# One-hots of a counting phase with the 17 steps innermost and 16-bit operands, in a graph network kernel

**Trace summary.** The page is one execution under the profiler, slowest core; times in us unless marked ns, Lnnn a source line. Parts: engine busy times, 40 slices in busy tenths (PEclk is TensorE's granted clock), DMA queues, the critical chain, the costliest instruction groups (busy, mean ns, idle before and its releaser), DMA issues.

```text
span 7081.5 us, 128398 instructions
## 1 busy us (share of the span) xinstructions
PE 5857.1 (83%) x37821; PEld 3594.0 (51%) x37822; DVE 5481.0 (77%) x16478; ACT 1242.6 (18%) x2469; POOL 4720.9 (67%) x4568
## 2 busy tenths in 40 slices
PE   2784558669999399996999969997899969999498
PEld 2663224435555255553555535554555545555376
DVE  9888998889999788775887768776787767777534
ACT  0442444201111011111111111111111110101022
POOL 0887777167777567776777767776677767777500
PEclk9876789879999699997999979998899979999799
DMA  1221225323333233332333323333334333333332
GB/s 53 81 81 60 86 95 180 103 73 110 116 110 117 71 116 129 121 126 87 128 128 124 123 93 129 125 123 115 99 129 128 121 107 112 121 126 121 130 121 84
DMA packets 276619, 779.06 MB, mean 110 GB/s; under 512 B 107978, under 2 KB 156904, under 8 KB 231048
## 3 DMA queue, kind: packets, MB, share of 16 engines
q1 hardware_dynamic: 90824, 491.76, 18.1%
q0 software_dynamic: 145920, 249.73, 14.0%
q10 hardware_dynamic: 39744, 36.19, 2.0%
HBM read 409.09 MB, written 368.25 MB: 110 GB/s over the span
## 4 chain that ended last, share of the span: by engine, by line
POOL 28%; PE 27%; DVE 19%; issue 18%; DMA 6%; DVEq 2%; ACT 0%; POOLq 0%; SPq 0%
POOL edge_rows L649 26%; PE psum L817 17%; DMA edge_rows<-table,src_i 4%; PE psum L875 4%; DVE edge_rows L1531 4%; DVE hot_area L1481 3%; DVE hot_area L1425 2%; PE psum L866 2%; PE psum L881 2%; DVE hot_area L1428 2%; POOL R L649 2%; DVE region L1232 1%; DVE region L1161 1%; DVE edge_rows L1161 1%; DVEq L1420 1%
## 5 line engine op out<-in xcount | busy, mean ns | idle before, releaser
L817 PE MATMUL psum<-region,hot_area 128*128 128x384 bf16 (+1 forms) x27600 | 4559.2, 327 | 181.6 <-DVE hot_area L1481 125.7
L817 PEld LDWEIGHTS psum<-region,hot_area 128*128 128x128 bf16 x27600 | 2675.6, 97 | 2064.4 <-DVE hot_area L1481 183.6
L649 POOL DMA_INDIRECT edge_rows<-table,src_i x2990 | 2977.2, 996 | 1036.4 <-issue 907.1
L1481 DVE TENSOR_SCALAR hot_area<-ids_row,node_id 128x512 bf16<-128x512 int16 x6900 | 2335.1, 362 | 205.3 <-PE psum L817 197.5
L1531 DVE SCALAR_TENSOR_TENSOR edge_rows<-edge_rows,key 128x128 f32<-128x128 f32 x3680 | 1261.5, 343 | 538.7 <-DMA edge_rows<-table,src_i 533.0
L653 POOL DMA_INDIRECT payload_sorted<-sorted_sb,dst_i x782 | 868.3, 1110 | 403.8 <-issue 237.8
L1066 ACT ACTIVATE region<-psum 128x384 f32<-128x384 f32 (+1 forms) x1104 | 454.3, 499 | 2033.9 <-PE psum L817 2032.2
L649 POOL DMA_INDIRECT edge_rows<-wide_table,dst_i x598 | 688.1, 1151 | 182.2 <-issue 182.2
L855 PE MATMUL psum<-hot_area 128*128 128x400 bf16 x992 | 245.0, 403 | 229.3 <-DVE hot_area L1428 226.4
L1066 ACT ACT_TABLE_LOAD x110 | 141.1, 1283 | 1509.6 <-PE psum L817 1508.6
L1440 DVE TENSOR_TENSOR region<-region,psum 128x512 f32<-128x512 f32 (+1 forms) x336 | 205.7, 628 | 235.8 <-PE psum L875 233.7
(11 more groups left out here) (288 smaller groups left out, 3606.1 us busy)
## 6 DMA issues: line engine op xcount, KB each, us to landing
running_d<-edge_rows SPq DMA_DIRECT2D x230, 1088.0 KB
hot_area<-pair_counts SPq DMA_DIRECT2D x34, 1600.0 KB
running_s<-edge_rows SPq DMA_DIRECT2D x46, 1088.0 KB
edge_rows<-table,src_i POOLq DMA_INDIRECT x2990
ids_row<-fetched_ids_d ACTq DMA_DIRECT2D x230, 128.0 KB, 3.0
R<-pair_counts SPq DMA_DIRECT2D x16, 1600.0 KB, 6.7
H<-hi_rows SPq DMA_DIRECT2D x47, 544.0 KB
pair_counts<-R SPq DMA_DIRECT2D x13, 1600.0 KB
```

The costliest lines, as they stand in the source:

```text
L649: pool.indirect_dma_start(out=out_, out_offset=None, in_=table_, in_offset=bass.IndirectOffsetOnAxis(ap=index, axis=0)).then_inc(done, 16)
L817: last = nc.tensor.matmul(fetched_ps[s][j][:, 0:PARTS * width], node_hot[g][:, b, j * P:(j + 1) * P], parts[:, t, :, 0:width], start=t == ...
L1481: made = v.tensor_scalar(node_hot[g][:, b, 0:KP[s] * P], ids_row[s][:], node_id[:, t:t + 1], None, ALU.is_equal)
```

**Old kernel.**

| what | us |
|---|---|
| median of three runs | 7080.9 |
| profiled execution, its own time / its span | 7083.32 / 7081.5 |
| counting phase on VectorE (first one-hot to the next instruction, L1171) | 15.39 to 146.33 |
| VectorE busy from 60 to 100 us | 40.00 of 40.00 |
| TensorE busy from 60 to 100 us (granted clock 1.00) | 8.83 of 40.00 |
| TensorE's wait for the one-hots, 46 waits | 104.3 |
| GpSimd's wait before the first scatter of the sort, for VectorE | 165.8 |
| one-hots of the sort, from | 155.90 |
| VectorE / TensorE busy over the whole span | 5481.0 / 5857.1 |

**Computes.**

```python
def reference(x, src, dst, edge_attr_16, ...):
    edge_index = jnp.stack([src, dst])
    h = jnp.maximum(_layernorm(x, axis=-1), 0.0)
    x = x + _L0_gnn_ref(h, edge_index, ...)                 # segment_sum(h[dst], src) / degree
    h = jnp.maximum(_layernorm(x, axis=-1), 0.0)
    x = x + _L1_gnn_ref(h, edge_index, edge_attr_16, ...)   # zeros.at[src].add(attention * Wh[dst])
    h = jnp.maximum(_layernorm(x, axis=-1), 0.0)
    x = x + _L2_gnn_ref(h, edge_index, ...)                 # 5 rounds of segment_max(h[src], dst)
    h = jnp.maximum(_layernorm(x, axis=-1), 0.0)
    x = x + _L3_gnn_ref(h, edge_index, ...)                 # both directions, / sqrt(degree)
    return x
```

**Modification.** Only the counting phase changes its layout. The same bytes of each one-hot buffer are seen as (n, k) with the step k innermost, so that all three operands of the comparison have unit stride in 17 elements: a table `iota_steps` (128 x 17, each value 17 times, fp16, made once), the hi and lo of the chunk's 17 edges in fp16 (copied once), repeated over n by a step of zero, and the output. TensorE then reads weights and moving columns at a step of 17 elements. The sort goes on with the old layout and 32-bit operands.

```diff
@@ buffers
         hi_rows = [take([K * P], I16) for s in range(RING)]
+        src_hi_h = take([BLOCK_GROUPS * P], F16)
+        src_lo_h = take([BLOCK_GROUPS * P], F16)
+        take = carver(U[:].rearrange("p t d -> p (t d)")[:, 2 * BLOCK_GROUPS * P:])
+        iota_steps = take([P, K], F16)
...
+        flat_hi = [hi_hot[s].rearrange("p k n -> p (k n)").rearrange("p (n k) -> p n k", k=K) for s in range(RING)]
+        flat_lo = [lo_hot[s].rearrange("p k n -> p (k n)").rearrange("p (n k) -> p n k", k=K) for s in range(RING)]
@@ TensorE
                     for k in range(K):
-                        last = nc.tensor.matmul(count_ps, hi_hot[s][:, k, :], lo_hot[s][:, k, :],
+                        last = nc.tensor.matmul(count_ps, flat_hi[s][:, :, k], flat_lo[s][:, :, k],
                                                 start=False, stop=False)
@@ VectorE
             step(v.tensor_copy(hi_rows_out, hi_rows_ps))
+            step(v.tensor_copy(src_hi_h[:, 0:STEPS], src_hi[:, 0:STEPS]))
+            step(v.tensor_copy(src_lo_h[:, 0:STEPS], src_lo[:, 0:STEPS]))
+            step(v.tensor_copy(iota_steps, iota[:].unsqueeze(2).broadcast_to([P, P, K])))
             dve.sem_inc(hi_rows_made, 1)
...
                     dve.wait_ge(count_hot_used, n + 1)
-                    one_hot(hi_hot[s], P, src_hi, n)
-                    one_hot(lo_hot[s], TILES, src_lo, n).then_inc(count_hot_made, 1)
+                    for hot, width, value in ((flat_hi[s], P, src_hi_h), (flat_lo[s], TILES, src_lo_h)):
+                        last = v.tensor_tensor(hot, iota_steps[:, 0:width, :],
+                                               value[:, chunk(n)].unsqueeze(1).broadcast_to([P, width, K]), ALU.is_equal)
+                    last.then_inc(count_hot_made, 1)
```

**Forecast.** VectorE, making one-hots without a gap, was taken to bound the counting phase, on the path that sets the end. Saving 62 us in the loop and adding 4 us of copies gave -58, so 7023; predicted 7024 us, range 7017 to 7070.

**After the run.** New time over old: 0.992, so faster.

| kernel | median us | lowest, highest |
|---|---|---|
| before | 7084.21 | 7080.41, 7096.68 (4 runs) |
| after | 7030.71 | 7024.80, 7034.55 (4 runs) |

The ratio of after to before is 0.992, with a 95% interval of 0.9905 to 0.9935: faster by 53.5 us by the medians.

What follows compares the result with a forecast made beforehand.

Steps and rivals of the forecast that it cites:

- The mechanism: Counting phase: with 16-bit operands in unit-stride runs, VectorE's two-source comparison does two elements a cycle, half of the streaming.
- the two terms of the sum: Counting phase: 62 us saved over 46 chunks, and 4 us added for copies in front; sum -58.
- The phase lies on the path that sets the end: Counting on VectorE: the sort stands behind it, GpSimd's first scatter behind that; later stages keep their work and move earlier.
- The saving of the loop: Counting loop on VectorE: hi about 1.2 us, lo 0.29, 1.49 a chunk instead of 2.85; 46 x 1.36 = 62 us.
- The copies in front: Ahead of the counting loop: one copy of 2176 elements (2.4 us) and two of 782 (0.87 each), 4 us.
- TensorE's side, the doubt of the prediction: Counting matmuls: budget 88 ns each; if strided weight columns cost 0.9 ns extra each, 161 ns, 2.75 us a chunk, 7081.
- an earlier fall of the clock in the sort: Sort: the granted clock may fall a few microseconds sooner; left out of the sum.

**Why the prediction was right, and which of its terms were not.**

The prediction took half of VectorE's streaming time off each chunk, 62 us in all, added 4 us of copies and passed the difference of 58 us through to the end: 7024 us, in a range of 7017 to 7070. Measured were 7030.7 us, 53.5 less than before. The mechanism was right; the two terms of the sum were both put too large.

- **The main cause.** VectorE bounds the counting phase, and the comparison went from one element a step to two, because both of its sources became 16-bit and step by one along the row, as its output already did. A chunk went from 2.85 to 1.57 us, over 46 chunks 59 us. Each half of the change alone gave nothing: with 16-bit operands in the old layout, where the value operand repeats one element along the row, a chunk took 2.84 us and the kernel 0.9999 of the time before (interval 0.9990 to 1.0009); with the new layout and 32-bit sources, of which the index operand repeats along the row, 2.84 us and 1.0003 (0.9993 to 1.0012). This is as the Trainium skill has it (Vector Engine (DVE) Microarchitecture Reference, section 5.1, Performance modes), where two elements a cycle ask for 2-byte types and a step of one in all sources and the destination, and where one element read again and again by a two-source operation with 2-byte operands stays at one. The 2.84 us with 16-bit operands agree with the second; the 2.84 us with 32-bit sources agree with the first without telling type and step apart.
- **The phase lies on the path that sets the end.** The prediction passed the whole gain through to the end, since the sort stands behind the counting in VectorE's order. The sort's first one-hot came 55.7 us earlier, the first attention product 54.9, the median time fell by 53.5. Two forms of the changed kernel measured side by side show the same: one whose sort began at 101.0 us took 7018.1 to 7022.8 us, one with a delay of 9.8 us put ahead of its counting loop, whose sort began at 109.8 us, took 7027.3 to 7039.6. (Against the change itself, measured apart, the delay shows as 9 us by the ratios and 3 by the medians, within the noise of both.)
- **The saving of the loop was put at 62 us and was 59.** The prediction took 1.49 us a chunk, half of the streaming; a chunk took 1.57. Rows of 17 do not stream as 8.5 pairs. With rows padded to 18 and starting even, a hi one-hot took the same 1.27 us, and where rows of 18 started on an odd element it took 1.40. In numbers: per row of 17 nine steps of 1.05 ns, 128 x 9 x 1.05 = 1.21 us, and about 0.06 us fixed. In the same section the Trainium skill says that with two sources a pair may span two rows of odd length, and that 4-byte alignment makes no difference. Two elements a step do hold without alignment here (1.27 us for rows of 17 from even and odd starts), but in time the rows behave as if they shared no pair, and rows of 18 are not indifferent to the start; the measurement decides.
- **The copies in front were put at 4 us and cost 2.55** (first one-hot at 17.94 us instead of 15.39). Two casts from fp32 to fp16 of 782 elements took 0.57 us each, not the 0.87 of an fp32 copy, and the table of 2176 took 1.29, not 2.4. The two errors partly cancel, which was luck: -62 + 4 = -58 was forecast, -59 + 2.55 = -56 came at the start of the sort. The median at the end fell by 53.5; the 2 us between are within the noise.
- **TensorE's side, the doubt of the prediction.** It feared that each of 128 strided weight columns costs as much extra as a strided moving column seemed to in the sort (0.9 ns), 161 ns a matmul and 2.75 us a chunk. A matmul took 67 ns (28 before) at a granted clock of 1.00, 1.25 us a chunk against VectorE's 1.57, so VectorE stayed the bound. With the weights alone strided it took 64 ns: the weights' stride costs 36 ns, 0.3 ns a column, and that of the 25 moving columns adds 3 ns beside it. The 0.9 ns read from the sort, where moving columns are strided beside contiguous weights, was thus not a price per strided column that could be carried to the weights; whether moving columns cost it in this phase beside contiguous weights was not tried. But 39 ns more a matmul are real: they took TensorE's slack from 2.22 to 0.33 us a chunk, which leaves little for a VectorE still faster. The prediction left an earlier fall of the clock in the sort out of its sum, and none cost time: over the sort's first 50 us the granted clock averaged 0.90 in both kernels, and from its first to its last one-hot the sort took 405.1 us before and 405.5 after.
- **What stays open.** With the hi one-hot alone in the new form the sort began 47.1 us earlier, as expected, but the kernel gained only 30 us (7060.3 against 7090.2). In its profiled execution the loss fell in the five max rounds, 4297.0 us against 4276.6 before, with VectorE waiting 610.0 us in total for gathered rows instead of 548.6. The time at which the rounds begin is not the reason: the changed kernel with 18 elements a row fixed its first rows at 2329.1 us, this one at 2328.9, and its rounds took 4277.7 us. The changed kernel shows a smaller loss of this kind: its rounds took 4288.4 us with 572.6 us of this wait, while the five other kernels that were tried, and the one before, lie at 4273.2 to 4279.2 us with 536.8 to 551.6. So in the profiled executions the 12 us that the change lost between the fix of rows after the attention scan (60.9 us earlier) and the last one (49.1) go with this wait. Why one program's gathers land later than another's was not found, and no run shows that it comes from the change.

**What to carry to other kernels.**

A two-source comparison on VectorE doubled its rate here when both sources and the output were 16-bit and stepped by one in the innermost dimension; 16-bit types alone gave nothing while one operand repeated an element along the row. So turn the loop so that the repeat lies outside, and build the other operand once as a table. If the innermost rows are odd in length, an element more costs nothing as long as the rows start on an even element; from an odd start it cost a tenth more. Before turning a layout that TensorE reads, compare its pace with strided weights (here 28 to 64 ns a matmul) with the new pace of the engine that makes them.

**What the runs showed of the hardware.**

- A fp16 comparison with two sources took, as far as one rule fits all cases tried, a step of about 1.05 ns for each 4-byte word that a row of its value operand touches: 9 steps for 17 elements, 9 for 18 from an even start, 10 for 18 from an odd start (1.27, 1.27 and 1.40 us for 128 rows). Which of the operands' rows sets this was not varied beyond the value operand's start.
- A one-source cast from fp32 to fp16 whose source repeats each element 17 times wrote 2176 elements in 1.29 us and 2304 in 1.36, 0.55 ns an element or about two in a step of 1.05 ns, though its source is 32-bit and does not step by one.
- With 128 x 128 fp16 weights read at a step of 34 bytes a matmul took 64 ns against 28 with contiguous ones, at a granted clock of 1.00; 25 moving columns at that step as well brought it to 67 ns.
